# Slots and prologue re-ordered, a shorter argmax, and a new order of the routing and the gathers, in an attention and mixture-of-experts kernel

### Which function is being tuned?

```python
x = x + attn(layernorm(x))     # 8 x 2048 x 1024, 8 heads of 128
x = x + ffn(layernorm(x))

# attn: gated delta rule, here in chunks of 128 tokens
v = xf @ W_write.T; gate, beta = sigmoid(xf @ W_gate.T), sigmoid(xf @ W_beta.T)
decay = -exp(A_log) * softplus(xf @ W_alpha.T + dt_bias)
rk = xf / norm(xf)             # per head; wk = rk shifted by one token
A = solve_triangular(eye + strict_lower(wk_beta @ wk.T * L), eye)
v = A @ (v * beta); wkcd = A @ (wk_beta * exp(dec))
for each chunk:                # S is carried from chunk to chunk
    v_new = v_i - wkcd_i @ S
    o_i = rk_i * exp(dec_i) @ S + (rk_i @ wk_i.T * L_i) @ v_new
    S = S * exp(dec_last) + (wk_i * dw).T @ v_new
return x + (o * gate) @ W_out.T

# ffn: 4 experts, the best one for each token, hidden width 4096
top = argmax(x @ Wr + br)
out = sum_e (top == e) * (relu(x @ We1[e] + be1[e]) @ We2[e] + be2[e])
```

### Which lines change?

- Slots: on ScalarE the insertions of the triangular strips (L1596 to L1600) and the normalization of a later tile come in another order against the copies of the transposed rows; TensorE's transposes of a later tile go from the head of a slot to its end, one slot ahead; gates, softplus, decay and statistics of later tiles are placed anew, the statistics one tile at a time.
- Prologue: chunk 0's masks and queries stand ahead of the second group's rows; the identity has a semaphore of its own.
- Routing: the argmax goes by a maximum over the four logits, and ties go by a minimum over indices; the token slots are worked out ahead of the weight indices; the row buffers are cleared at the end of the slots; the last row store is issued by ScalarE's queue.
- Experts: the rows of block b+1 are gathered in the first half of block b, results are scattered in its second half.

```diff
 # prog_sync, behind the slots
+    eng.wait_ge(k.sem.s_vk, 2 * NCH)
     for c in range(8):
         eng.dma_start(k.w1f(c), ...)
-    store(NCH - 1)
 # prog_scalar, behind the slots
     act_x2T(nc, eng, k, NCH - 1, 0)
+    eng.wait_ge(k.sem.s_nr, NCH)
+    eng.dma_start(dr["x2d"][(NCH - 1) * 128:NCH * 128, :], k.xr[(NCH - 1) % 3]).then_inc(d_st(k, NCH - 1), 16)
 # prog_scalar, a slot
         if n > 0:
             act_x2T(nc, eng, k, n - 1, 0)
         if more:
             act_u2(nc, eng, k, m)
-        if n in (1, 3):
-            act_rstd(nc, eng, k, n + 11)
+        if n + 11 < NCH:
+            act_xn(nc, eng, k, n + 11)
+        if n > 0:
+            act_x2T(nc, eng, k, n - 1, 1)
         if n + 2 < NCH:
             act_insert(nc, eng, k, n + 2)
         if n > 0:
-            act_x2T(nc, eng, k, n - 1, 1)
             act_logits(nc, eng, k, n - 1)
-        if n + 11 < NCH:
-            act_xn(nc, eng, k, n + 11)
 # prog_tensor, a slot
-        if n + 10 < NCH:
-            pe_xnT(nc, eng, k, n + 10)
...
         if more:
             pe_values(nc, eng, k, m)
             pe_ks(nc, eng, k, m)
+        if n in (2, 6):
+            pe_decay(nc, eng, k, n // 4 + 2)
+        if n + 11 < NCH:
+            pe_xnT(nc, eng, k, n + 11)
         if n > 0:
             pe_router(nc, eng, k, n - 1)
 # prog_tensor, prologue
-    eng.wait_ge(k.sem.d_gc, 80)
-    eng.wait_ge(k.sem.s_init, 1)
+    eng.wait_ge(k.sem.d_id, 16)
     for t in range(5):
         pe_xnT(nc, eng, k, t)
+    eng.wait_ge(k.sem.d_gc, 64)
+    eng.wait_ge(k.sem.s_init, 1)
 # prog_gpsimd, behind the slots
+    last_token, last_weight, last_bias = eng.to_reg(2047), eng.to_reg(4095), eng.to_reg(511)
+    eng.wait_ge(k.sem.s_ot, 2 * NCH)
+    g.memset(k.x2g(0, 0), 0.0)
+    g.memset(k.x2g(0, 1), 0.0)
     eng.wait_ge(k.sem.s_p, 2 * NCH)
+    g.memset(k.x2g(1, 0), 0.0)
+    g.memset(k.x2g(1, 1), 0.0)
     eng.wait_ge(k.sem.s_lgv, NCH)
+    g.memset(k.x2g(2, 0), 0.0)
+    g.memset(k.x2g(2, 1), 0.0).then_inc(k.sem.s_clr, 1)
     for slot in range(3):
         eng.wait_ge(d_st(k, slot), 16 * ((18 - slot) // 3))
-    for slot in range(3):
-        g.memset(k.x2g(slot, 0), 0.0)
-        g.memset(k.x2g(slot, 1), 0.0)
-    eng.drain()
+    eng.wait_ge(k.sem.s_clr, 1)
     eng.wait_ge(k.sem.s_idx, 1)
-    last_token, last_weight, last_bias = eng.to_reg(2047), eng.to_reg(4095), eng.to_reg(511)
     for u in range(2):
         gather_rows(nc, eng, k, dr, 0, u, last_token)
+    eng.wait_ge(k.sem.s_wdx, 1)
 # prog_gpsimd, a block
-            if b > 0 and c < 2:
+            if b >= 1 and b + 1 < NB and c in (2, 4):
                 eng.wait_ge(k.sem.s_h1, 32 * b + 4 * c + 2)
-                eng.wait_ge(k.sem.s_y, 4 * b)
-                scatter_rows(nc, eng, k, out_d, b - 1, c, last_token)
+                if b >= 2:
+                    eng.wait_ge(d_y(k, (b + 1) % 3), 32 * ((b - 2) // 3 + 1))
+                gather_rows(nc, eng, k, dr, b + 1, c // 2 - 1, last_token)
...
         for c in range(8):
+            eng.wait_ge(k.sem.s_g2f, 8 * b + c + 1)
             if b + 1 < NB:
-                eng.wait_ge(k.sem.s_g2f, 8 * b + c + 1)
                 # we2t gather into k.w2f(c)
-            if b + 2 < NB:
-                if c in (0, 2):
-                    if b >= 1:
-                        eng.wait_ge(d_y(k, (b + 2) % 3), 32 * ((b - 1) // 3 + 1))
-                    gather_rows(nc, eng, k, dr, b + 2, c // 2, last_token)
...
+            if b > 0 and c < 2:
+                eng.wait_ge(k.sem.s_y, 4 * b)
+                scatter_rows(nc, eng, k, out_d, b - 1, c, last_token)
 # vector_route
-    for e in range(4):
-        # 3 compares and 2 products for each expert, with drains between
+    v.tensor_reduce(cmp, lt, mybir.AxisListType.X, ALU.max)
+    eng.drain()
+    v.tensor_tensor(m, lt, cmp[:, :, None].broadcast_to([128, 16, 4]), ALU.is_ge)
+    eng.drain()
+    v.scalar_tensor_tensor(lt, m, -4.0, rt[:, 0:4][:, None, :].broadcast_to([128, 16, 4]), ALU.mult, ALU.add)
+    eng.drain()
+    v.tensor_reduce(cmp, lt, mybir.AxisListType.X, ALU.min)
+    eng.drain()
+    v.tensor_tensor(m, lt, cmp[:, :, None].broadcast_to([128, 16, 4]), ALU.is_equal).then_inc(k.sem.s_m, 1)
+    eng.drain()
```

More of the change, by code:

```diff
@@ L307 @@
     "s_lg", "s_e1", "s_g1", "s_z", "s_dec", "s_rows", "s_cs",
-    "s_m", "s_cnt", "s_oh", "s_slot", "s_idx", "s_clr",
+    "s_m", "s_cnt", "s_oh", "s_slot", "s_idx", "s_wdx", "s_clr",
     "s_xh", "s_tx", "s_xT2", "s_h1", "s_relu", "s_g2f", "s_y", "s_be2",
@@ L367, in prog_gpsimd @@
     g = nc.gpsimd
-    eng.dma_start(k.identb, dr["c_ident"][:]).then_inc(k.sem.d_gc, 16)
+    eng.dma_start(k.identb, dr["c_ident"][:]).then_inc(k.sem.d_id, 16)
     eng.dma_start(k.wgba, dr["wgbaT"].rearrange("(k p) c -> p k c", p=128)).then_inc(k.sem.d_gc, 16)
@@ L440, in prog_gpsimd @@
         for c in range(8):
+            eng.wait_ge(k.sem.s_g2f, 8 * b + c + 1)
             if b + 1 < NB:
-                eng.wait_ge(k.sem.s_g2f, 8 * b + c + 1)
                 nc.gpsimd.indirect_dma_start(out=k.w2f(c), out_offset=None, in_=dr["we2t"][:], in_offset=rows_at(k.widx_u[:, b + 1, c:c + 1]),
                                              bounds_check=last_weight, oob_is_err=False).then_inc(d_w2(k, c), 16)
-            if b + 2 < NB:
-                if c in (0, 2):
-                    if b >= 1:
-                        eng.wait_ge(d_y(k, (b + 2) % 3), 32 * ((b - 1) // 3 + 1))
-                    gather_rows(nc, eng, k, dr, b + 2, c // 2, last_token)
[L450 to L455, removed]
+            if b > 0 and c < 2:
+                eng.wait_ge(k.sem.s_y, 4 * b)
+                scatter_rows(nc, eng, k, out_d, b - 1, c, last_token)
+            if b + 2 < NB and c == 4:
+                eng.wait_ge(k.sem.s_relu, 32 * b + 32)
+                gather_bias1(nc, eng, k, dr, b + 2, last_bias)
+            if b + 2 < NB and c == 6:
+                eng.wait_ge(k.sem.s_be2, b + 2)
+                gather_bias2(nc, eng, k, dr, b + 2, last_bias)
     eng.wait_ge(k.sem.s_y, 4 * NB)
@@ L561, in prog_tensor @@
     pe_gates(nc, eng, k, 1)
-    pe_xnT(nc, eng, k, 9)
[L563 to L568, removed]
+    pe_kT(nc, eng, k, 0)
+    pe_e2(nc, eng, k, 0, 0)
+    pe_e2(nc, eng, k, 0, 1)
+    pe_decay(nc, eng, k, 1)
+    pe_qb(nc, eng, k, 0, 0)
+    pe_qb(nc, eng, k, 0, 1)
+    pe_xnT(nc, eng, k, 9)
+    pe_rows(nc, eng, k, 1)
+    pe_e1(nc, eng, k, 4)
+    pe_e1(nc, eng, k, 5)
     pe_y16(nc, eng, k, 0)
@@ L577, in prog_tensor @@
     pe_ks(nc, eng, k, 0)
-    pe_rows(nc, eng, k, 1)
-    pe_e1(nc, eng, k, 4)
-    pe_e1(nc, eng, k, 5)
+    pe_xnT(nc, eng, k, 10)
     eng.wait_ge(k.sem.d_wo, 16)
@@ L591, in prog_tensor @@
             pe_y16(nc, eng, k, m)
-        if n in (2, 6):
-            pe_gates(nc, eng, k, n // 4 + 2)
-        if more:
             pe_e2(nc, eng, k, m, 0)
@@ L599, in prog_tensor @@
             pe_y32(nc, eng, k, m)
+        if n in (2, 6):
+            pe_gates(nc, eng, k, n // 4 + 2)
         pe_out(nc, eng, k, n)
-        if n in (2, 6):
-            pe_decay(nc, eng, k, n // 4 + 2)
         if more:
@@ L991, in prog_vector @@
     dve_gates(nc, eng, k, 1)
[L992 to L997, removed]
     dve_attn(nc, eng, k, 0, 0)
     dve_attn(nc, eng, k, 0, 1)
+    dve_logsig(nc, eng, k, 1)
     dve_query(nc, eng, k, 0, 0)
     dve_query(nc, eng, k, 0, 1)
+    dve_decay(nc, eng, k, 1)
+    dve_xnT(nc, eng, k, 9)
+    dve_rows(nc, eng, k, 1)
+    dve_mn(nc, eng, k, 4)
+    dve_mn(nc, eng, k, 5)
+    dve_transpose_out(nc, eng, k, 0)
+    dve_head_stats(nc, eng, k, 10, 0)
     dve_y16(nc, eng, k, 0)
@@ L1006, in prog_vector @@
     dve_y64(nc, eng, k, 0)
+    dve_head_stats(nc, eng, k, 10, 1)
+    dve_sums(nc, eng, k, 10)
     dve_rhs(nc, eng, k, 0)
-    dve_rows(nc, eng, k, 1)
+    dve_moments(nc, eng, k, 10)
     for c in range(4, 6):
-        dve_mn(nc, eng, k, c)
         dve_strips(nc, eng, k, c)
+    dve_xnT(nc, eng, k, 10)
     for n in range(NCH):
@@ L1014, in prog_vector @@
         more = m < NCH
-        if n + 10 < NCH:
-            dve_xnT(nc, eng, k, n + 10)
         if more:
             dve_y16(nc, eng, k, m)
-        if n in (2, 6):
-            dve_gates(nc, eng, k, n // 4 + 2)
-        if more:
             dve_t16(nc, eng, k, m)
@@ L1026, in prog_vector @@
             dve_attn(nc, eng, k, m, 1)
+            dve_t1(nc, eng, k, m)
         if n in (2, 6):
-            dve_logsig(nc, eng, k, n // 4 + 2)
+            dve_gates(nc, eng, k, n // 4 + 2)
+        if n in (1, 3):
+            dve_moments(nc, eng, k, n + 11)
         if more:
-            dve_t1(nc, eng, k, m)
             dve_query(nc, eng, k, m, 0)
@@ L1034, in prog_vector @@
         if n in (2, 6):
-            dve_decay(nc, eng, k, n // 4 + 2)
+            dve_logsig(nc, eng, k, n // 4 + 2)
+        if n in (0, 2):
+            dve_head_stats(nc, eng, k, n + 12, 0)
         if n > 0:
             dve_row_scale(nc, eng, k, n - 1)
+        dve_x2(nc, eng, k, n, 0)
+        dve_x2(nc, eng, k, n, 1)
```

(67 more changed lines are left out.)

### What does the profiler show before the change?

How to read it: one execution, slowest core, us unless ns; L and a number is a source line. 1 busy time by engine, 2 the same in 40 slices (tenths; PEclk the granted TensorE clock), 3 DMA queues, 4 the chain that set the end, 5 groups by cost and what they waited for, 6 DMA issues and landing times.

```text
span 1288.7 us, 22849 instructions; the slowest of 8 cores (1256.3 to 1288.7 us)
## 1 busy us (share of the span) xinstructions
PE 1028.5 (80%) x8188; PEld 710.2 (55%) x8188; DVE 431.4 (33%) x956; ACT 476.4 (37%) x940; POOL 423.5 (33%) x482
## 2 busy tenths in 40 slices
PE   1525757777787788861999999979998999899995
PEld 0423545555555556541857566647665665658572
DVE  6674766666656655634010101010101010110100
ACT  2223745555555665610504142314131322314140
POOL 3150362226232723203243433143315333433200
PEclk9956978788798988875999999979999999999998
DMA  5633639962993111175801399949994997101000
GB/s 136 131 57 58 83 39 133 120 91 59 122 117 64 35 50 50 40 216 166 283 16 40 77 186 210 179 94 190 209 194 102 195 231 163 50 2 50 1 2 0
DMA packets 49803, 136.66 MB, mean 106 GB/s; under 512 B 23152, under 2 KB 24096, under 8 KB 41504
## 3 DMA queue, kind: packets, MB, share of 16 engines
q0 software_dynamic: 39616, 94.29, 41.8%
q1 hardware_dynamic: 10080, 40.91, 11.0%
HBM read 427.84 MB, written 36.72 MB: 360 GB/s over the span
## 4 chain that ended last, share of the span: by engine, by line
PE 63%; DVE 11%; ACT 10%; issue 8%; another core or an unknown queue 3%; DVEq 3%; POOL 1%; ACTq 0%; POOLq 0%
PE pq L927 25%; PE pq L943 21%; ACT arena L1596 3%; PE pq L896 3%; ACT arena L1600 3%; PE pq L802 3%; DVE arena L1198 2%; DVE arena L1077 2%; ACT arena L1571 1%; PE pq L747 1%; PE pq L887 1%; PE pq L682 1%; ACT arena L1639 1%; PE pq L686 1%
## 5 line engine op out<-in xcount | busy, mean ns | idle before, releaser
L927 PE MATMUL pq<-arena 128*128 128x256 bf16 x2816 | 320.9, 277 | 31.9 <-ACT arena L1521 30.3
L1521 ACT ACTIVATE arena<-pq,arena 128x256 bf16<-128x256 f32 x352 | 163.5, 474 | 452.9 <-PE pq L927 406.6
L927 PEld LDWEIGHTS pq<-arena 128*128 128x128 bf16 x2816 | 278.2, 99 | 75.1 <-issue 37.1
L943 PE MATMUL pq<-arena 128*128 128x512 bf16 x1408 | 309.0, 379 | 0.0
L943 PEld LDWEIGHTS pq<-arena 128*128 128x128 bf16 x1408 | 136.9, 98 | 159.0
L1426 DVE COPY arena<-pq 128x1024 bf16<-128x1024 bf16 x22 | 15.2, 692 | 489.1 <-PE pq L956 422.5
L438 POOL DMA_INDIRECT arena<-we1t,widx_u x80 | 79.7, 996 | 191.6 <-PE pq L927 185.6
L443 POOL DMA_INDIRECT arena<-we2t,widx_u x80 | 80.1, 1001 | 141.7 <-PE pq L943 129.0
L481 POOL TENSOR_TENSOR arena<-arena 128x1024 bf16<-128x1024 bf16 x16 | 31.6, 1978 | 256.1 <-PE pq L735 240.1
L1067 DVE TENSOR_TENSOR arena<-pq,arena 128x512 f32<-128x512 f32 x44 | 27.3, 684 | 124.3 <-PE pq L943 106.2
L802 PE MATMUL pq<-arena 128*128 128x512 bf16 x256 | 64.4, 398 | 0.5 <-ACT arena L1634 0.5
(11 more groups left out here) (220 smaller groups left out, 1386.6 us busy)
## 6 DMA issues: line engine op xcount, KB each, us to landing
arena<-x SPq DMA_DIRECT2D x29, 512.0 KB, 4.6
x2d<-arena SPq DMA_DIRECT2D x16, 513.0 KB, 7.4
w1b<-we1t POOLq DMA_DIRECT2D x16, 512.0 KB
w2b<-we2t POOLq DMA_DIRECT2D x16, 512.0 KB
arena<-w1b SPq DMA_DIRECT2D x8, 1024.0 KB, 17.2
arena<-w2b SPq DMA_DIRECT2D x8, 1024.0 KB, 10.8
arena<-wwT POOLq DMA_DIRECT2D x1, 2048.0 KB, 20.4
arena<-woT POOLq DMA_DIRECT2D x1, 2048.0 KB, 17.7
```

The source lines that it names most:

```text
L927: mm = nc.tensor.matmul(pk[i % 3][:, 0:256], k.w1(c)[:, kc, fi * 128:(fi + 1) * 128], k.xhT(b % 2)[:, kc, :], start=(kc == 0), stop=(kc == ...
L943: mm = nc.tensor.matmul(pk[4 + u * 2 + jh][:, 0:512], k.h1(c * 4 + fs)[:, u * 128:(u + 1) * 128], k.w2(c)[:, fs, jh * 512:(jh + 1) * 512], ...
L1521: s.activation(k.h1(f), k.pk[(b * 32 + f) % 3][:, 0:256], AF.Relu, bias=k.be1g(b % 2)[:, f:f + 1]).then_inc(k.sem.s_relu, 1)
```

### How fast was the old version?

| | before |
|---|---|
| median of 3 runs | 1294.52 us (1294.29 to 1298.86) |
| profiled execution: its own time | 1290.41 us |
| profiled execution: span of the slowest core (7) | 1288.7 us |
| spans of the eight cores | 1256.3 to 1288.7 us |
| PE, DVE, ACT, POOL busy, core 7 | 1028.5, 431.4, 476.4, 423.5 us |
| prologue, 0 to 205 us: PE busy | 100.3 us |
| slots, 205 to 570 us: PE busy | 288.5 us |
| routing, 570 to 612 us: PE busy | 7.7 us |
| experts, 612 to 1289 us: PE busy | 632.1 us |

### What was predicted before the run?

It took TensorE as busy 288.5 of 365 us in the slots, waiting about 34 us in the routing, and nearly filled by its products in the blocks. Gains of 15 + 2 + 8 + 4 = 29 us gave 1266 us, range 1246 to 1286.

### Did it help?

New time over old: 0.9829, so faster.

| | before | changed |
|---|---|---|
| median (4 runs each) | 1296.69 us | 1277.8 us |
| ratio, with its 95% interval | | 0.9829 [0.9801, 0.9858] |
| profiled execution: slowest span | 1288.7 us (core 7) | 1270.8 us (core 3) |
| prologue, to the first product of slot 0 | 132.5 us | 136.5 us |
| slots, to the last router product | 436.4 us | 401.1 us |

The four stretches are medians of the eight cores of one profiled execution. (The table ahead of the prediction cut the prologue at 205 us; the first slot starts at 132 us.) The kernel is 19 us faster by the medians, and 22 us by its fast runs alone (1272.3 against 1294.5 us, which the ratio compares), as the medians also take in runs in which one die had a lower clock.

A forecast was written before the change was run, and what follows sets the result against it.

The forecast's parts named there:

- the four terms: Gains forecast by stretch: slots 15 us, prologue 2 us, routing 8 us, blocks 4 us; sum 29 us.
- Slots: Copy put ahead of the 5.4 us insertion removes most of the router product's 21.1 us wait in 13 slots: 15 us.
- The rival: Slots: later insertion and slot-end transposes delay y16, 30 us lost against 14 gained, 1310 us; slower by over 0.5%: 0.08.
- Routing: Before the first gather: indices alone release it, argmax shrinks from 4.6 to about 1.5 us, weight indices leave path: 8 us.
- Prologue: Ahead of the slots: gives 2 us, as its head still waits for the first statistics.
- Blocks: Expert blocks: gathers held back by scatters no longer stall the queue; bias waits small on the slowest core: 4 us.

### Why the time fell in the range though three of the four terms were off

The kernel went from 1296.69 to 1277.8 us, ratio 0.9829 [0.9801, 0.9858]. The main cause of the gain is one swap on ScalarE, which lets the router's product run under a 5.4 us insertion (copies of triangular strips that the next slot needs): alone it shortened the slots from 436.4 to 406.1 us. The main cause of the gain's small size is the new order of the row gathers, which gives back 25 us in the expert blocks. The prediction of 1266 us with a range of 1246 to 1286 us held the time by luck, as its errors cancel: it summed 15 us from the slots, 2 from the prologue, 8 from the routing and 4 from the blocks; measured were 35, -4, 9 and -25.

- **Slots: right mechanism, mis-sized term.** The prediction took the router's wait for the copied rows, 21.1 us in 13 slots, as the most that could be won, and wrote off 6 us of it to the next slot and to a lower TensorE clock. With the copy put ahead of the insertions alone, the slots became 30 us shorter and the kernel took 0.9786 [0.9698, 0.9875] of its time. It missed two things. The first is the wait on the other engine: on core 7 ScalarE idled 42.0 us in 15 slots for the router's result before it could go on to the next slot, and that fell to 7.3 us with the swap. Before, the insertions held up the router, and then ScalarE stood idle while the router ran. With the swap the two run at once, and their share of the chain that ended last went from 99 to 28 us. The second is the clock, which went up: granted were 0.87 in the slots of core 7 before and 0.91 with the swap and with the change. TensorE's idle time in the slots fell by 10 us and its busy time for the same products by 21 us, so two thirds of the 30 us are products that ran faster.
- **Slots, the rest.** Moving the tiles' transposes to slot ends on top of the swap gave 1.5 us more in the slots. The last 3 us came with edits that were not tried by themselves, among them the places of the statistics and gates.
- **The rival.** The strongest way to a slower kernel was that later insertions would hold up y16, the next slot's first product of the inverse. In the changed kernel y16 waits 0.5 us for them in all slots of core 7.
- **Routing: right.** 9 us against 8. The argmax went from 4.5 to 1.4 us, and the gather now follows the indices by 1.1 us. These edits are worth more than 9 us once the slots are fast: with the swap alone the routing took 46.5 us, since the last row store then landed after the indices were ready, and in the changed slots with the changed routing 32.5 us.
- **Prologue: wrong, small.** 2 us were expected and 4 us lost, with the first product of slot 0 at 136.5 instead of 132.5 us on the median core. It was 132 to 133 us in every kernel with the old prologue; which of its moves costs it was not tried.
- **Blocks: the step that failed.** The prediction said that gathers held back by scatters no longer stall the queue, and put down a gain of 4 us. It looked at GpSimd's stalls and not at the time from issue to use. Before, the rows of a block were issued in the second half of two blocks ahead: on core 3 the second of the two gathers went out 37 to 65 us before TensorE wanted the rows. Now they are issued in the first half of one ahead, 25 us before, and 13 to 14 us in two blocks where GpSimd still stalls on a scatter. The queue did not get slower: around a change of expert, whose weight slices take 42 to 60 us to land, the second gather took up to 53 us to land before, and it takes 33 to 38 us in core 3's three waits now. What changed is that the lead no longer covers it. The blocks grew from 662.0 to 686.7 us, all but 1 us of it in TensorE's idle time (32.8 to 56.3 us): it waited 42 us for tokens, while 9 to 31 us of other waits went away. Those were not small on the slowest core, as the prediction had it, but 30.3 us, put down by the profile to ScalarE's bias step; their cause was not tried.
- **Blocks, the runs that show it.** With the old order of gathers and scatters put back, the changed kernel took 1242.83 us, 0.9678 [0.9624, 0.9732] of the kernel before; with the new order alone, the old kernel took 1308.06 us against 1283.41 us. With the rows issued ahead of the same half block's slices the wait was still 31 us. With the scatters back in the first half, which removed GpSimd's stalls, it was 47 us, and moving the rows back as well took it to nothing and the blocks from 692.2 to 660.5 us. So the late issue behind the earlier slices is the cause, and the stalls are not.

In the changed kernel's trace the rows issued at 702.6 us landed 32.6 us later, as the queue of slices drained, where rows issued into an idle queue landed in 4.3 us. The Trainium skill, page "DMA: Bandwidth & Descriptors", section "Two DMAs through the same engine are not ordered", says that within one queue of one DMA engine descriptors start in order. The trace agrees with this.

### What carries over to other kernels?

For an engine that runs in program order, price a swap by both waits, that of the consumer and that of the engine which then waits for the consumer's result; here they were 23.4 and 42.0 us in the slots. They do not add up to the gain, as idle time can turn up elsewhere: 30 us were gained, 10 us of them in TensorE's idle time and 21 us in faster products. For a gather that shares a queue with bulk loads, count the lead from issue to use against the time that the loads ahead take to land, and leave the small gather its lead even when that makes the issuing engine stall. When stretches differ in what limits them, sum and check them one by one, since a total can hide a loss of 25 us.

### What did the runs show of the hardware?

- With one wait of TensorE per slot taken away by the swap on ScalarE, the clock granted in the slots of core 7 went from 0.87 to 0.91. That is a mean of two levels, 1.2 and 2.4 GHz: TensorE was at the lower one for 117 us of the slots before, and for 75 us with the swap. Before, 11 of its 21 falls to the lower level came right behind a wait of TensorE at the router (0.8 to 4.8 us), and with the swap 1 of 14.
- The 513 KB row store landed in 22.5 us when issued on SyncE's queue behind the 1 MB weight loads (core 7, before), and in 14.5 us when issued from ScalarE's queue beside them (core 3, changed). Over the eight cores it was 19.3 to 22.5 and 10.8 to 14.5 us. The Trainium skill, page "DMA: Bandwidth & Descriptors", section "Queues, rings and completion order", says that each DMA engine takes turns between the queues that it has work for; the shorter landing agrees, though the loads in flight were not the same in the two kernels.
- With the clearing of the buffers, a drain and three register loads ahead of it, GpSimd's first gather started 4.33 us after the engine's last work; with the register loads and the clearing done early and no drain, it followed the indices by 1.1 us. Which of these costs the time was not tried.
